# Graph attention with residual and layer norm: single packs throughout, and pass two's targets spread by TensorE

## What was changed

- No packs of two units: each of the 64 units is packed by itself.
- The terms of heads 2 and 3 are spread by TensorE as well, in four products ahead of and amid the maxima, and copied to `d_bc` by ScalarE. The DRAM tensor, the transposition, the store and the broadcasting DMA go; the loads of the adjacency's upper half wait for the last spread.
- One unit instead of two goes in block order at the end of pass one, five instead of four at the end of pass two.
- The masks are shared out anew: VectorE takes three of unit 3, two of two units in three from unit 32 to 53 (before: from 46 on), and one of each unit from 54 on. ScalarE makes two signs of unit 4 earlier.
- After the pack of a unit, not ahead of it, stand the value steps (`low_parts`, `product`); the product comes one unit later.
- The six steps that end pass one stand at units 54 to 59, one at each, instead of at every second unit from 36 on; bias and residual are added on VectorE behind the last unit.

```diff
+    SPREAD_BANK = [2, 2, 2, 4]
-    PAIRED = range(8, 60, 2)
-    EDGE = [2, 4]
+    PAIRED = range(0)
+    EDGE = [1, 5]
...
-    FIRST_ENDS = 7
-    ENDS_AT = 4
-    KEEP_WARM = (14, 6, 26)
+    FIRST_ENDS = 6
+    ENDS_AT = UNITS + 22
+    KEEP_WARM = 12
...
     def vector_pairs(k):
         if k < EARLY_UNITS:
-            return PAIRS[:2]
+            return PAIRS[:3] if k == EARLY_UNITS - 1 else PAIRS[:2]
...
-        return PAIRS[:2] if k >= UNITS + 14 and k % 3 else PAIRS[:1]
+        return PAIRS[:2] if k % 3 and k < ENDS_AT else PAIRS[:1]
...
-            sp.wait_ge(a_loaded[SPREAD_AT], 16)
-            sp.dma_start(d_bc[:, HP:HEADS, :], d_spread.rearrange("(h b) p -> h (b p)", h=HEADS)[HP:HEADS, :]
-                         .partition_broadcast(P)).then_inc(dbc_loaded, 16)
...
-            zero_products(KEEP_WARM[0], 1)
-            pe.wait_ge(drows_copied, 1)
+                if c == CHUNKS - 2:
+                    pe.wait_ge(dbc_scalar, 2 * HP)
+                    spread_target(2, 0)
+
+            spread_target(2, 1)
...
-            zero_products(KEEP_WARM[1], 2)
+            pe.wait_ge(h_copied, CHUNKS)
+            spread_target(3, 0)
             pe.wait_ge(diag_ready, 1)
             nc.tensor.matmul(ps[:, 1, 0:MAXIMA], ones[:, :], mx_diag[:, :], start=True, stop=True).then_inc(mxa_ready, 1)
-            zero_products(KEEP_WARM[2], 2)
+            spread_target(3, 1)
+            zero_products(KEEP_WARM, 0)
...
+                pack_unit(k)
                 n = (k + 1) // VU
                 if (k + 1) % VU == 0 and n < PASSES * VCHUNKS:
                     low_parts(n)
-                    if n + 1 < PASSES * VCHUNKS:
-                        product(n + 1)
-                pack_unit(k)
-                at, odd = divmod(k - UNITS - ENDS_AT, 2)
-                if not odd and 0 <= at < FIRST_ENDS:
-                    end_first_pass(at)
+                if k % VU == 0 and k // VU + 1 < PASSES * VCHUNKS:
+                    product(k // VU + 1)
+                if 0 <= k - ENDS_AT < FIRST_ENDS:
+                    end_first_pass(k - ENDS_AT)
...
             pool.wait_ge(h_ready, CHUNKS)
+            pool.wait_ge(dbc_ready, 2 * HEADS)
             for u in range(ADJ_HALF, UNITS):
                 load(u)
```

More of the change, by code:

```diff
@@ L54, in gat_residual_layernorm @@
     CAST_FROM = VCHUNKS + 1
-    SPREAD_AT = 12
-    RES_CAST = CAST_FROM + 1
-    TURN_AT = 3
     XLOADS = [512, 512, 1024, 1024, 1024, 1024, 1024, 1024, 512, 512]
@@ L69, in gat_residual_layernorm @@
     NEGATED_EARLY = 2
-    EARLY_COMPARES = ((3, 0, 0), (4, 0, 1), (5, 1, 0), (6, 1, 1), (7, 2, 0), (8, 2, 1), (10, 3, 0), (12, 3, 1))
-    EARLY_SIGNS = ((3, 0), (5, 0), (7, 1), (9, 1), (11, 2), (13, 2), (15, 3), (15, 3))
+    EARLY_COMPARES = ((3, 0, 0), (4, 0, 1), (5, 1, 0), (6, 1, 1), (7, 2, 0), (8, 2, 1), (10, 3, 0), (11, 3, 1), (11, 3, 2))
+    EARLY_SIGNS = ((3, 0), (5, 0), (7, 1), (9, 1), (11, 2), (13, 2), (15, 3))
     FIRST_PACK = 9
@@ L152, in gat_residual_layernorm @@
         d_col = sb("d_col", [P, HEADS, BLKS], F32)
-        d_rows = sb("d_rows", [HEADS * BLKS, P], F32)
-        d_spread = nc.dram_tensor("d_spread", (HEADS * BLKS, P), F32).ap()
         w_m = sb("w_m", [P, HEADS, BLKS], F32)
@@ L195, in gat_residual_layernorm @@
         dcol_copied = sem("dcol_copied")
[L196 to L199, removed]
         dbc_ready = sem("dbc_ready")
@@ L235, in gat_residual_layernorm @@
         res_biased = sem("res_biased")
+        first_added = sem("first_added")
         zeros_ready = sem("zeros_ready")
@@ L273, in _ @@
                 sp.dma_start(x_all[:, starts[i]:starts[i + 1]], xT[:, starts[i]:starts[i + 1]]).then_inc(x_loaded[i], 16)
-            sp.wait_ge(drows_copied, 1)
-            sp.dma_start(d_spread, d_rows[:, :]).then_inc(drows_stored, 16)
-            sp.wait_ge(drows_stored, 16)
-            sp.wait_ge(a_loaded[SPREAD_AT], 16)
-            sp.dma_start(d_bc[:, HP:HEADS, :], d_spread.rearrange("(h b) p -> h (b p)", h=HEADS)[HP:HEADS, :]
-                         .partition_broadcast(P)).then_inc(dbc_loaded, 16)
             sp.wait_ge(a_loaded[UNITS - 1], 16)
@@ L304, in spread_target @@
             def spread_target(h, half):
-                nc.tensor.matmul(ps[:, 2 + half, :], w_rhs[:, ROW + h:ROW + h + 1].to_broadcast([P, P]),
+                nc.tensor.matmul(ps[:, SPREAD_BANK[h] + half, :], w_rhs[:, ROW + h:ROW + h + 1].to_broadcast([P, P]),
                                  x_all[:, half * PIECE:(half + 1) * PIECE], start=True, stop=True).then_inc(dbc_ready, 1)
@@ L327, in _ @@
                     spread_target(1, 1)
[L328 to L334, removed]
-            zero_products(KEEP_WARM[0], 1)
-            pe.wait_ge(drows_copied, 1)
+                if c == CHUNKS - 2:
+                    pe.wait_ge(dbc_scalar, 2 * HP)
+                    spread_target(2, 0)
+            spread_target(2, 1)
+            pe.wait_ge(consts_ready, 1)
             pe.wait_ge(mx_ready, 1)
             nc.tensor.transpose(ps[0:MAXIMA, 0, 0:P], mx[:, :], ident[:, :]).then_inc(mxT_ready, 1)
-            zero_products(KEEP_WARM[1], 2)
+            pe.wait_ge(h_copied, CHUNKS)
+            spread_target(3, 0)
             pe.wait_ge(diag_ready, 1)
             nc.tensor.matmul(ps[:, 1, 0:MAXIMA], ones[:, :], mx_diag[:, :], start=True, stop=True).then_inc(mxa_ready, 1)
-            zero_products(KEEP_WARM[2], 2)
+            spread_target(3, 1)
+            zero_products(KEEP_WARM, 0)
             def open_block(i, b):
@@ L346, in open_block @@
                     pe.wait_ge(sums_out, b + 1)
-                elif b == HBANK:
-                    pe.wait_ge(h_copied, CHUNKS)
+                elif SPREAD_BANK[2] <= b < SPREAD_BANK[3] + 2:
+                    pe.wait_ge(dbc_scalar, HEADS + b - SPREAD_BANK[2] + 1)
                 nc.tensor.matmul(ps[:, b, 0:1], zeros16[:, :], zeros16[:, 0:1], start=True, stop=False, skip_group_check=True)
@@ L409, in copy_target @@
                 act.wait_ge(dbc_ready, 2 * h + half + 1)
-                nc.scalar.copy(d_bc[:, h, half * PIECE:(half + 1) * PIECE], ps[:, 2 + half, :]).then_inc(dbc_scalar, 1)
+                nc.scalar.copy(d_bc[:, h, half * PIECE:(half + 1) * PIECE], ps[:, SPREAD_BANK[h] + half, :]).then_inc(dbc_scalar, 1)
             turn = 0
@@ L426, in _ @@
                     copy_target(1, 1)
-                if c == TURN_AT:
-                    act.wait_ge(drows_ready, 1)
-                    nc.scalar.copy(d_rows[:, :], ps[0:HEADS * BLKS, 0, 0:P]).then_inc(drows_copied, 1)
+                if c == CHUNKS - 1:
+                    copy_target(2, 0)
+                    copy_target(2, 1)
                 for at, k in EARLY_SIGNS:
@@ L432, in _ @@
                         j, h = scalar_pairs(k)[turn % 2]
+                        closing = turn % 2 == len(scalar_pairs(k)) - 1
                         act.wait_ge(s_copied, 1)
@@ L435, in _ @@
                         last = sign(k, j, h)
-                        if turn % 2:
+                        if closing:
                             last.then_inc(signs_ready, 1)
@@ L454, in signs @@
                     act.wait_ge(units_done, k - NMASK + 1)
-                for j, h in scalar_pairs(k):
+                for j, h in scalar_pairs(k)[2 if k == EARLY_SIGNED else 0:]:
                     last = sign(k, j, h)
@@ L463, in _ @@
             for u in range(FIRST_UNITS):
+                if u == 0:
+                    copy_target(3, 0)
                 act.wait_ge(first_f, u + 1)
@@ L466, in _ @@
                                fbuf[:, 0, u * QU:(u + 1) * QU, :, :].rearrange("p (t h) k v -> p t (h k v)", t=UT)).then_inc(first_hi, 1)
+                if u == 0:
+                    copy_target(3, 1)
             act.wait_ge(shifted, 2)
@@ L469, in _ @@
             nc.scalar.activation(e12[:, QC:SC, 1], s_shift[:, QC:SC], ACT.Exp, scale=0.2).then_inc(exps_ready, 1)
+            for j, h in scalar_pairs(EARLY_SIGNED)[:2]:
+                sign(EARLY_SIGNED, j, h)
             high_parts(0)
             for k in range(EARLY_SIGNED, TOTAL):
-                if k == UNITS:
-                    act.wait_ge(dbc_loaded, 16)
                 signs(k)
@@ L665, in compare_unit @@
                 if k == UNITS:
-                    dve.wait_ge(dbc_loaded, 16)
+                    dve.wait_ge(dbc_scalar, 2 * HEADS)
                     dve.wait_ge(negated, 3)
@@ L693, in end_first_pass @@
                     last = nc.vector.reciprocal(rden[:, :, :], total[:, :, :, FO])
-                elif at == 5:
+                else:
                     dve.wait_ge(first_end, 5)
                     last = nc.vector.tensor_tensor(first, total[:, :, :, 0:FO], rden[:, :, :].unsqueeze(3).to_broadcast([P, BLKS, HP, FO]), ALU.mult)
[L697 to L700, removed]
                 last.then_inc(first_end, 1)
@@ L731, in _ @@
                     low_parts(n)
-                    if n + 1 < PASSES * VCHUNKS:
-                        product(n + 1)
```

(17 more changed lines are left out.)

## What the kernel has to compute

```python
h_prime = (x @ weight.T).reshape(n, heads, f_out)
alpha_src = jnp.sum(h_prime * att_src, axis=-1)
alpha_dst = jnp.sum(h_prime * att_dst, axis=-1)
C = alpha_src[None, :, :] + alpha_dst[:, None, :]
adj_t = adj_matrix.T[..., None]
tau = adj_t * jnp.exp(jnp.maximum(0.2 * C, C))
tau_sum = jnp.sum(tau, axis=1, keepdims=True)
z = jnp.einsum('mnh,nhf->mhf', adj_t * (tau / tau_sum), h_prime)
...
x = _layernorm(x + z.reshape(n, heads * f_out) + bias)
```

## Baseline

| | before |
|---|---|
| time, median of 3 runs (lowest to highest) | 240.24 us (239.67 to 240.59) |
| profiled execution: time of the run, span of its slowest core | 240.93 us, 239.2 us |
| TensorE matmul busy | 209.2 us (87%) |
| VectorE busy | 207.1 us (87%) |
| ScalarE busy | 199.8 us (84%) |
| GpSimd busy | 34.4 us (14%) |
| adjacency loads, 16 to the lower and 16 to the upper half | 256 KB each, 24.4 and 67.1 us from issue to landing |

### Profiler output for the unedited kernel

How to read it: one execution, slowest core, us unless ns; L and a number is a source line. 1 busy time by engine, 2 the same in 40 slices (tenths; PEclk the granted TensorE clock), 3 DMA queues, 4 the chain that set the end, 5 groups by cost and what they waited for, 6 DMA issues and landing times.

```text
span 239.2 us, 7324 instructions; the slowest of 8 cores (237.2 to 239.2 us)
## 1 busy us (share of the span) xinstructions
PE 209.2 (87%) x3292; PEld 202.5 (85%) x3292; DVE 207.1 (87%) x273; ACT 199.8 (84%) x225; POOL 34.4 (14%) x67
## 2 busy tenths in 40 slices
PE   1999969996799999987799999999979899999910
PEld 1678859996799999977798999999979899999910
DVE  2359878998999997968979999998999999993783
ACT  2389867999999999999899799999999999921331
POOL 2015786000000000000000060000000000000550
PEclk9999999999799999999999999999999999999995
DMA  6999999999999999999954120202020202000011
GB/s 117 269 281 124 95 83 89 86 81 87 83 196 106 85 88 82 85 83 80 89 51 111 39 49 0 48 3 49 3 45 3 48 0 48 3 3 3 4 44 44
DMA packets 9856, 17.27 MB, mean 72 GB/s; under 512 B 1088, under 2 KB 3424, under 8 KB 9696
## 3 DMA queue, kind: packets, MB, share of 16 engines
q0 software_dynamic: 5616, 10.28, 47.6%
q1 hardware_dynamic: 4064, 6.38, 9.8%
q10 hardware_dynamic: 144, 0.13, 0.2%
HBM read 39.52 MB, written 0.54 MB: 167 GB/s over the span
## 4 chain that ended last, share of the span: by engine, by line
DVE 33%; ACT 25%; PE 24%; issue 11%; another core or an unknown queue 2%; DMA 2%; POOL 1%; POOLq 0%; SPq 0%; DVEq 0%
ACT mask L405 22%; PE ps L371 12%; DVE mask L560 11%; DVE mask L542 10%; PE ps L367 6%; PE ps L320 4%; DVE vals L649 3%; DVE fbuf L657 3%; PE ps L305 2%; DMA x_all<-in_xT 2%; ACT vals L449 1%; ACT hp L422 1%; POOL rstd L941 1%; DVE stats L809 1%
## 5 line engine op out<-in xcount | busy, mean ns | idle before, releaser
L371 PE MATMUL ps<-vals,mask 128*128 128x132 f16 x2048 | 182.1, 220 | 0.0
L405 ACT ACTIVATE mask<-d_bc,s_all 128x1024 fp8e4<-128x1024 f32 x161 | 169.3, 1139 | 0.0
L371 PEld LDWEIGHTS ps<-vals,mask 128*128 128x128 fp8e4 x2048 | 160.1, 97 | 0.0
L367 PE MATMUL ps<-vals,adj_low 128*128 128x132 f16 x512 | 91.4, 223 | 5.7 <-DVE mask L560 5.6
L367 PE MATMUL ps<-vals,x_all 128*128 128x132 f16 x512 | 90.0, 221 | 5.2 <-DVE mask L560 5.2
L542 DVE TENSOR_SCALAR mask<-d_bc,neg_s 128x1024 fp8e4<-128x1024 f32 x95 | 69.3, 770 | 1.9 <-DMA x_all<-in_adj 1.3
L367 PEld LDWEIGHTS ps<-vals,adj_low 128*128 128x128 fp8e4 x512 | 49.8, 97 | 6.7 <-issue 3.8
L367 PEld LDWEIGHTS ps<-vals,x_all 128*128 128x128 fp8e4 x512 | 49.2, 96 | 6.1 <-DVE mask L560 4.4
L560 DVE SCALAR_TENSOR_TENSOR mask<-mask,x_all 128x2048 int32<-128x2048 int32 (+1 forms) x18 | 36.8, 2052 | 4.8 <-DMA x_all<-in_adj 4.8
L560 DVE SCALAR_TENSOR_TENSOR mask<-mask,adj_low 128x2048 int32<-128x2048 int32 (+1 forms) x20 | 37.2, 1859 | 1.8 <-ACT mask L405 1.7
L914 POOL DMA_DIRECT2D vals<-fbuf x7 | 3.7, 534 | 151.4 <-DVE fbuf L657 141.2
(11 more groups left out here) (90 smaller groups left out, 75.0 us busy)
## 6 DMA issues: line engine op xcount, KB each, us to landing
adj_low<-in_adj POOLq DMA_DIRECT2D x16, 256.0 KB, 24.4
x_all<-in_adj POOLq DMA_DIRECT2D x16, 256.0 KB, 67.1
x_all<-in_xT SPq DMA_DIRECT2D x6, 512.0 KB, 10.9
vals<-fbuf POOLq DMA_DIRECT2D x7, 264.0 KB, 2.9
x_all<-in_xT SPq DMA_DIRECT2D x4, 256.0 KB, 11.9
d_bc<-d_spread SPq DMA_DIRECT2D x1, 1024.0 KB, 11.9
x_res<-in_x_own SPq DMA_DIRECT2D x1, 512.0 KB, 5.5
out<-y SPq DMA_DIRECT2D x3, 128.0 KB, 1.8
```

What stands on the lines that cost most here:

```text
L367: nc.tensor.matmul(ps[:, b, HP * 2 * PW:SETS * 2 * PW].rearrange("p (l h v) -> p l h v", l=2, h=HP), adj_unit(u)[:, j, m], v.rearrange("p ...
L371: last = nc.tensor.matmul(ps[:, b, h * 2 * PW:(h + 1) * 2 * PW].rearrange("p (l w) -> p l w", l=2), mask_of(k, j, h)[:, m], v[:, :, h * PW ...
L405: return nc.scalar.activation(mask_of(k, j, h), d_bc[:, i * HP + h, :], ACT.Sign, bias=s_all[:, at:at + 1], saturate=False)
```

## A guess before measuring

VectorE was taken to bound pass two: packs of pass one end 6.6 us earlier, 5.2 us more work follows, about one given back, so the last pack falls 2.3 earlier; with 22.9 behind it, 237.8 us, range 235.4 to 240.6.

## Measured

Run time went down by 1.2%.

The changed kernel takes 237.08 us in the median of 4 runs (236.94 to 237.49); the kernel before took 239.95 us beside it (239.41 to 240.59). The ratio is 0.9882, with an interval of 0.9852 to 0.9912: 2.9 us faster. The profiled execution took 237.16 us.

What follows compares the result with a forecast made beforehand.

Steps and rivals of the forecast that it cites:

- VectorE sets the pace in pass two: Between the last packs of passes one and two, VectorE works almost without a gap, 86.7 us in all.
- Without the broadcast the loads end about 3.7 us earlier: Adjacency loads in pass one: dropping the 1 MB broadcast is worth about 3.7 us; last unit lands near 120.6 us.
- pass one's packs end at about 123 us instead of 129.6: End of pass one on VectorE: earlier loads and held idle time let its packs end 6.6 us earlier.
- Behind that point VectorE has 5.2 us more to do: After pass one's packs: split pairs 2.1, two comparisons 1.5, value work 2.3, less a residual addition of 0.7 us.
- gets about one back: VectorE after pass one's packs: about 1 us returned, since ScalarE, with fewer signs, is no longer waited for.
- the last pack falls near 214: End of pass two's packs on VectorE: last pack near 214 us, 2.3 earlier.
- The splitting of fourteen pairs: VectorE behind pass one's packs: fourteen paired packs made single cost 0.15 us each, 2.1 us.
- The end stays at 22.9 us: From last pack to end of span: a chain on VectorE and GpSimd, left at 22.9 us although five units spread the sums.
- The slower way: Whole kernel, chance 0.14: loads don't speed up, last pack 0.7 us late, longer block order adds a microsecond, 241.8 us.

## Review

### Why the prediction was right in its total and wrong in several steps

The main cause: the changed kernel is 2.9 us faster (ratio 0.9882, 0.9852 to 0.9912) because VectorE gets through its packs sooner. From its first packs to its last three it needs 171.4 us on every core, before 174.9 to 177.7, and it starts no earlier (35.0 to 36.8 us in both kernels). On the slowest cores of the two profiled executions pass one's last pack ends at 123.65 instead of 129.58 us, and TensorE opens pass two 4.9 us earlier, at 130.57 instead of 135.44. VectorE's last pack of all ends 5.3 us earlier, at 210.99 instead of 216.29 us, and 1.5 us are given back behind it, where TensorE's clock fell. That makes the 3.8 us between the two spans (239.2 and 235.4 us); the medians of all executions lie 2.9 us apart. Three parts carry the gain, and undoing any one of them alone loses the gain or nearly all of it, or more: with a 1 MB broadcast put back among the loads the kernel took 240.44 us (0.9989, VectorE waiting for adjacency again), with the bias addition back on GpSimd 240.23 us (0.9983, two comparisons in 3.50 us instead of 1.42), with the old shares of the masks 246.58 us (1.0266, 11.1 us of waits for ScalarE's signs). Their prices are those inside the changed kernel, where VectorE has no slack, and don't add up to a gain on the kernel before. There the broadcast's removal alone gave 239.75 us (0.9988, no difference): VectorE waited for ScalarE instead. All three parts together gave 239.67 us (0.9985), with the value steps moved as well 0.9967 (0.9932 to 1.0002): TensorE was then late. As far as these runs show, the gain needs every limit moved at once. Which part of the change moved TensorE's is open.

Point by point:

- *VectorE sets the pace in pass two.* Held in the changed kernel: from the first packs to the last three it needed 171.4 us on every core, without a wait that counts. In the kernel before this step failed: TensorE was busy in all of the 30 us from 189 to 219, and its first bank closed 1.9 us after the last pack, so nothing at the end waited for that pack. VectorE was one of three limits that lie close together there; the prediction counted as if it were the only one, and the change happened to move the other two.
- *Without the broadcast the loads end about 3.7 us earlier, and pass one's packs end at about 123 us instead of 129.6.* Held. The DMA engines fell idle some 4 us earlier, the 6.1 us of waits for the adjacency were gone, and the last pack of pass one ended at 123.65.
- *Behind that point VectorE has 5.2 us more to do and gets about one back, so the last pack falls near 214.* This step failed: the stretch between the last packs of the two passes grew by 0.6 us, not 4.2, and the last pack fell at 210.99. Two terms account for most of that. The splitting of fourteen pairs was priced by lengths, 0.15 us each; instructions overlap a little, and from start to start two single packs (1.135 us each) cost only 0.07 more than a pair (2.20): 1.0 instead of 2.1. And the stretch of before held 2.1 us that the prediction didn't see, a comparison of 2.85 us beside GpSimd's addition, which the change moves away. That is 3.2 of the 3.6 us.
- *The end stays at 22.9 us, as a chain on VectorE and GpSimd.* The number held on six of the eight cores, 22.8 us from the last pack's end, and failed on the other two, the slowest among them: 24.4. There TensorE, short of masks from 206 to 211 us, fell to half its clock for some 3 us, and from the start of the last packs to the first sums it took 7.9 us instead of 6.3. The reason given for the number failed on all of them: five units in block order do draw the sums apart, as with four in the changed kernel the end was 1.4 us shorter also on cores without the fall. What kept it at 22.8 is that in the kernel before TensorE was behind at that point, with the first sums 7.3 us after the start of the last packs instead of 6.3.
- *The slower way: the loads don't speed up, pass one ends at 125.5, the last pack comes 0.7 us late, 241.8 us.* Its own terms don't give the 0.7: 5.2 us more work against 4.1 us gained is 1.1 late, or 0.1 with the microsecond given back. With a 1 MB broadcast put back the kernel took 240.44 us. Pass one ended at 126.2, much as stated, but the last three packs started 2.7 us earlier than before (210.06 against 212.80), and what took that away was the end, 28.6 us from there instead of 26.4, with TensorE at half its clock.

So 237.8 against 237.1 us owes its closeness to luck: two misses offset each other on the slowest core, 3 us too late at the last pack and 1.5 too short behind it. The change as made also contains two steps backwards: paired packs put back gave 235.29 us (0.9764), four units in block order 234.5 us (0.9738); the two together were not run. The prediction saw that single packs cost time, but not what they do to TensorE at the end.

### What to carry to other kernels

When the pacing engine loses a wait, ask which engine would be waited for next, and how far behind it is: a part that is worth nothing alone can be worth the whole gain in company, and a part undone from the new kernel shows the price there, not what it would have given before. Look for instructions of the pacing engine that are longer than others of their group, and at what runs beside them: a mean hides one of 2.85 us among a hundred of 0.75. Price a split by start-to-start times, and keep the last units such that the matmul engine doesn't run dry just ahead of the final sums. Look at every core before explaining the end of the slowest: here it differed from six of the others.

### What the hardware showed that was not expected

**GpSimd holds VectorE up.** An addition of 128x1024 fp32 on GpSimd (2.92 to 3.31 us) stretched one comparison on VectorE from 0.75 to 2.85 us, and in another run two from 1.42 to 3.50. The Trainium skill, page "GPSIMD Engine Reference", section "Key points", says that the two engines share their SBUF interfaces, and that GpSimd contends with VectorE's instructions in a two-port mode or with two inputs in SBUF. The trace agrees in that the comparison of 2.85 us ran beside GpSimd's addition; which of the two conditions it met is not shown.

**TensorE's clock falls behind waits, and not on every core.** On the changed kernel's slowest core TensorE had waited for masks between 206 and 211 us (busy 0.22 us of the one from 208 to 209); it then ran at a granted 0.50, 1.2 instead of 2.4 GHz, with 12 matmuls in a microsecond instead of 21, and was back at 1.00 at 215. Core 2 had the same. On five other cores the clock fell earlier, to 0.50 near 132 us, behind the wait of 2.4 us for the copies of pass one's sums, and not at the end; on core 5 it fell at neither place, with the same wait of 2.4 us and 3.0 us of waits for masks. The early fall cost nothing at the end: from the last packs to the end those five cores took 26.3 us, as core 5 did, and the two with the late fall 27.9. In the kernels with four units in block order, or with pairs, the profiled slowest core shows 1.00 from 204 to 222 us. The Trainium skill, page "TensorE: Matmul & The Clock Gate", section "What's actually happening", describes the throttled state as the default, which activity releases; the fall from 1.00 to 0.50 behind the waits and the return while TensorE worked agree with that.
